# Bias rows of picked heads by indirect transfer, and the expert layer's bias on VectorE

## The edit

The zero-padded tile and the memset that clears it are gone. In b, the four bias rows are loaded to all partitions (4 KB on each), and VectorE adds each, times its gate, with four chained operations. In d, GpSimd fetches for each token the query-bias row and the output-bias row of its two heads with indirect transfers; the query-bias rows are turned by TensorE into the accumulator that the picked queries are added to, and the output-bias rows are added by VectorE, times the gate, in a new step `d_bias`, ahead of `d_spread`. The steps `b_columns`, `b_bias` (TensorE), `d_one_hot` (TensorE, ScalarE) and `d_columns` (TensorE, ScalarE) leave the lists.

```diff
-        clear_keys zero_padding a_power/0 a_power/1 b_power/0 b_power/1 c_power/0 c_power/1 kan_power/0
-        kan_power/1 src_power/0 src_power/1 d_fill/0 d_fill/1 ff_power/0 f_fetch/0 ff_power/1 f_fetch/1
+        clear_keys a_power/0 a_power/1 b_power/0 b_power/1 c_power/0 c_power/1 kan_power/0 kan_power/1 src_power/0
+        d_fetch:0/0 d_fetch:1/0 src_power/1 d_fill/0 d_fetch:0/1 d_fetch:1/1 d_fill/1 ff_power/0 f_fetch/0
+        ff_power/1 f_fetch/1
...
-        NPAD = HD + 2 * 256 + T * (P + RANKS * P)
-        PAD = sb("zero_padded", [P, NPAD])
-        BQ, BE, BO = PAD[:, 0:HD], PAD[:, 128:384], PAD[:, 384:640]
-        gT = [PAD[:, 640 + t * P:640 + (t + 1) * P] for t in range(T)]
-        OHT = [PAD[:, 896 + t * 256:896 + (t + 1) * 256] for t in range(T)]
+        BE = sb("expert_bias_rows", [P, E0, 256])
...
-            sp.wait_ge(padding_zeroed, 1)
-            sp.dma_start(BE[0:E0, :], bias_e).then_inc(expert_bias_in, 16)
+            sp.dma_start(BE.rearrange("p e o -> p (e o)"), bias_e.rearrange("e o -> (e o)").partition_broadcast(P)
+                         ).then_inc(expert_bias_in, 16)
...
-            sp.dma_start(BQ[0:EA, :], bias_q).then_inc(biases_in, 16)
-            sp.dma_start(BO[0:EA, :], bias_o).then_inc(biases_in, 16)
...
-            def zero_padding():
-                nc.gpsimd.memset(PAD[:, :], 0.0).then_inc(padding_zeroed, 1)
...
+            def d_fetch(t, k):
+                pool.wait_ge(*heads_found.at(t, 1))
+                table, rows, n, fetched = ((bias_q, query_rows, HD, query_rows_fetched), (bias_o, picked_rows, 256, head_rows_fetched))[k]
+                for r in range(RANKS):
+                    nc.gpsimd.indirect_dma_start(rows[t][:, r * n:(r + 1) * n], None, table,
+                                                 bass.IndirectOffsetOnAxis(ap=heads[t][:, r:r + 1], axis=0)
+                                                 ).then_inc(fetched[t], 16)
...
-            def gate_columns(k, n):
-
-                def step(t):
-                    pe.wait_ge(*gates_ready.at(t, k))
-                    pe.transpose(PS[t][0:n, 3, 0:P], gates[t][:, 0:n], ident[:, :]).then_inc(gT_mm.sem, 1)
-                return step
-
-            def gate_bias(k, loaded, count, weights):
-                def step(t):
-                    pe.wait_ge(loaded, count)
-                    pe.wait_ge(*gT_ready.at(t, k))
-                    mm(PS[t][:, 3, 0:256], gT[t], weights).then_inc(bias_mm.sem, 1)
...
-                    pe.wait_ge(*bias_added.at(t, GATE_B))
+                    pe.wait_ge(*logits_copied.at(t, GATE_B))
...
-            def d_one_hot(t):
-                pe.wait_ge(*oh_ready.at(t, 1))
+            def d_picked(t):
                 pe.wait_ge(*kd_ready.at(t, 1))
+                pe.wait_ge(query_rows_fetched[t], 16 * RANKS)
                 for r in range(RANKS):
-                    last = pe.transpose(PS[t][0:EA, 2, r * P:(r + 1) * P], OH[t][:, r, :], ident[:, :])
-                last.then_inc(oht_mm.sem, 1)
-
-            def d_columns(t):
-
-                pe.wait_ge(*head_gates.at(t, 1))
-                pe.transpose(PS[t][0:EA, 3, 0:P], gates[t][:, 0:EA], ident[:, :]).then_inc(dgt_mm.sem, 1)
-
-            def d_picked(t):
-                pe.wait_ge(biases_in, 32)
-                pe.wait_ge(*oht_ready.at(t, 1))
-                pe.wait_ge(*picked.at(t, 2))
-                mm(PS[t][:, 2, 0:RANKS * P], BQ, OHT[t], True, False)
-                for r in range(RANKS):
-                    last = mm(PS[t][:, 2, r * P:(r + 1) * P], QS[t][:, r, :], ident[:, :], False, r == RANKS - 1)
+                    mm(PS[t][:, 2, r * P:(r + 1) * P], query_rows[t][:, r * HD:(r + 1) * HD], ident[:, :], True, False)
+                    pe.wait_ge(*picked.at(t, 2))
+                    last = mm(PS[t][:, 2, r * P:(r + 1) * P], QS[t][:, r, :], ident[:, :], False, True)
...
-                    pe.wait_ge(*dgt_ready.at(t, 1))
+                    pe.wait_ge(*vd_ready.at(t, 1))
...
-                    pe.wait_ge(biases_in, 32)
-                    mm(PS[t][:, 0, 0:256], gT[t], BO, True, False)
...
-                    last = mm(PS[t][:, 0, 0:256], ET[t][:, e, :], o_w[:, e, :], False, e == EA - 1)
+                    last = mm(PS[t][:, 0, 0:256], ET[t][:, e, :], o_w[:, e, :], e == 0, e == EA - 1)
...
-            def d_one_hot(t):
-                act.wait_ge(*oht_mm.at(t, 1))
-                nc.scalar.activation(OHT[t][0:EA, :], PS[t][0:EA, 2, 0:RANKS * P], ACT.Copy).then_inc(oht_ready.sem, 1)
-
-            def d_columns(t):
-                act.wait_ge(*dgt_mm.at(t, 1))
-                nc.scalar.activation(gT[t][0:EA, :], PS[t][0:EA, 3, 0:P], ACT.Copy).then_inc(dgt_ready.sem, 1)
...
+                v.tensor_copy(heads[t][:, :], topi[t][:, 0:RANKS]).then_inc(heads_found.sem, 1)
...
-            def gate_columns(k, n):
-                def step(t):
-                    dve.wait_ge(*gT_mm.at(t, k))
-                    v.tensor_copy(gT[t][0:n, :], PS[t][0:n, 3, 0:P]).then_inc(gT_ready.sem, 1)
-                return step
-
             def b_bias(t):
                 dve.wait_ge(*down_added.at(t, 1))
-                dve.wait_ge(*bias_mm.at(t, GATE_B))
-                v.tensor_tensor(X[t][:, :], X[t][:, :], PS[t][:, 3, 0:256], ALU.add).then_inc(bias_added.sem, 1)
+                dve.wait_ge(expert_bias_in, 16)
+                for e in range(E0):
+                    ins = v.scalar_tensor_tensor(X[t][:, :], BE[:, e, :], gates[t][:, e:e + 1], X[t][:, :], ALU.mult, ALU.add)
+                    if e < E0 - 1:
+                        keep(t, ins)
+                        settle(t)
+                ins.then_inc(bias_added.sem, 1)
...
-                dve.wait_ge(*oh_gates.at(t, 1))
-                v.tensor_tensor(gates[t][:, 0:EA], OHG[t][:, 0, :], OHG[t][:, 1, :], ALU.add).then_inc(head_gates.sem, 1)
...
+            def d_bias(t):
+                dve.wait_ge(head_rows_fetched[t], 16 * RANKS)
+                for r in range(RANKS):
+                    settle(t)
+                    keep(t, v.scalar_tensor_tensor(QR[t][:, :], picked_rows[t][:, r * 256:(r + 1) * 256], gw[t][:, r:r + 1],
+                                                   QR[t][:, :], ALU.mult, ALU.add))
```

More of the change, by code:

```diff
@@ L98 @@
         first_idle keys_a fold_a a_turn/0 a_scores/0 a_turn/1 values_a a_probs/0 a_scores/1 a_values/0 keys_c
[L99 to L112, removed]
@@ L113 @@
-        f_gate/1 f_up:0/1 f_up:1/1 f_down:2/0 f_down:3/0 f_up:2/1 f_down:0/1 f_down:1/1 f_down:4/0 f_down:2/1
-        f_down:3/1 f_down:5/0 f_down:4/1 f_up:3/1 f_down:5/1 f_down:6/0 f_down:6/1 f_down:7/1 f_down:7/0
-        f_down:8/0 f_down:8/1
+        a_probs/1 values_c b_turn/0 a_values/1 b_gate/0 up:0/0 up:1/0 down:0/0 b_turn/1 up:2/0 b_gate/1 up:3/0
+        down:1/0 down:2/0 down:3/0 up:0/1 up:1/1 c_turn/0 down:0/1 c_query/0 up:2/1 c_scores:0/0 c_scores:1/0
+        up:3/1 c_probs:0/0 c_scores:2/0 down:1/1 down:2/1 down:3/1 c_probs:1/0 c_scores:3/0 c_residual/0
@@ new lines @@
+        c_probs:2/0 c_values:0/0 c_values:1/0 c_turn/1 c_probs:3/0 c_query/1 c_values:2/0 c_values:3/0 c_result/0
+        c_scores:0/1 c_scores:1/1 c_probs:0/1 kan_turn/0 c_scores:2/1 c_probs:1/1 c_scores:3/1 c_residual/1
+        c_values:0/1 c_values:1/1 c_probs:2/1 kan_base/0 c_probs:3/1 c_values:2/1 c_values:3/1 kan_mm:0/0
+        c_result/1 kan_mm_lower:0/0 kan_mm:1/0 kan_mm_lower:1/0 kan_turn/1 kan_idle:0/0 kan_idle:0/1 kan_idle:1/0
+        d_turn/0 kan_base/1 d_values_gate/0 d_keys/0 d_query:0/0 d_query:1/0 kan_mm:0/1 kan_mm_lower:0/1
@@ new lines @@
+        kan_mm:1/1 kan_mm_lower:1/1 d_picked/0 kan_idle:1/1 d_turn/1 d_rel:0/0 d_rel:1/0 d_values_gate/1
+        d_query:0/1 d_keys/1 d_query:1/1 d_scores/0 scores_idle:0/0 d_picked/1 d_probs:0/0 d_probs:1/0
+        d_values:0/0 d_rel:0/1 d_rel:1/1 d_values:1/0 d_scores/1 heads_idle:0/0 d_heads:0/0 d_heads:1/0 d_sum:0/0
+        d_sum:1/0 d_probs:0/1 scores_idle:0/1 d_probs:1/1 d_values:0/1 heads_idle:0/1 f_turn/0 d_values:1/1
+        f_gate/0 f_up:0/0 d_heads:0/1 f_up:1/0 d_heads:1/1 d_sum:0/1 d_sum:1/1 f_up:2/0 f_down:0/0 f_up:3/0
@@ L116 @@
+        f_turn/1 f_down:1/0 f_gate/1 f_up:0/1 f_up:1/1 f_down:2/0 f_down:3/0 f_up:2/1 f_down:0/1 f_down:1/1
+        f_down:4/0 f_down:2/1 f_down:3/1 f_down:5/0 f_down:4/1 f_up:3/1 f_down:5/1 f_down:6/0 f_down:6/1
+        f_down:7/1 f_down:7/0 f_down:8/0 f_down:8/1
     """,
@@ L119 @@
         a_factor/0 a_values/0 b_stats/0 a_factor/1 b_norm/0 values_c a_values/1 b_gate/0 b_stats/1 b_depth/0
[L120 to L132, removed]
+        b_best/0 b_spread/0 b_norm/1 down:0/0 b_bias/0 b_gate/1 down:1/0 down:2/0 down:3/0 c_stats/0 b_best/1
@@ new lines @@
+        c_norm/0 b_depth/1 b_spread/1 spline_less:0 spline_upper:0 spline_less:1 spline_upper:1 c_scores:0/0
+        c_scores:1/0 spline_lower:0 down:0/1 spline_lower:1 b_bias/1 c_scores:2/0 spline_less:2 spline_less:3
```

(47 more changed lines are left out.)

## The computation

```python
def _L0_ffn_ref(...):                                   # b: four experts
    dense_w = jnp.zeros((T, E)).at[jnp.arange(T)[:, None], top_idx].set(w_top)
    hid = jax.nn.relu(jnp.einsum('td,edh->teh', xf, ew1) + eb1[None, :, :])
    y = jnp.einsum('teh,ehd->ted', hid, ew2) + eb2[None, :, :]
    out = jnp.einsum('te,ted->td', dense_w, y)

def _moa(...):                                          # d: 2 of 8 heads for each token
    gates = _topk_gates(x @ gate_w, KA)
    q = (jnp.einsum('bsd,edh->bseh', x, q_w) + q_b) * HD ** (-0.5)
    scores = jnp.einsum('bqeh,bkh->beqk', q, k)
    rel_s = jnp.einsum('bqeh,rh->beqr', q, rel_table)
    ...
    out = jnp.einsum('bqeh,ehd,bqe->bqd', ctx, o_w, gates)
    return out + jnp.einsum('bqe,ed->bqd', gates, o_b)
```

## Baseline

| what | value |
|---|---|
| time, median of 3 (lowest, highest) | 164.01 us (162.33, 180.93) |
| the profiled execution's own time | 162.11 us |
| its span, slowest core (all cores) | 160.4 us (159.1 to 160.4) |
| granted TensorE clock, all cores | 0.995 to 1.0 of 2.4 GHz |
| TensorE matmuls busy | 149.3 us (93%) |
| VectorE busy | 104.7 us (65%) |
| ScalarE busy | 64.4 us (40%) |
| GpSimd busy | 15.6 us (10%) |
| chain that ended last, by engine | PE 77%, DMA 7%, ACT 6%, DVE 4%, issue 2% |

### Its profile

How to read it: one execution, slowest core, us unless ns; L and a number is a source line. 1 busy time by engine, 2 the same in 40 slices (tenths; PEclk the granted TensorE clock), 3 DMA queues, 4 the chain that set the end, 5 groups by cost and what they waited for, 6 DMA issues and landing times.

```text
span 160.4 us, 2637 instructions; the slowest of 8 cores (159.1 to 160.4 us)
## 1 busy us (share of the span) xinstructions
PE 149.3 (93%) x884; PEld 122.6 (76%) x884; DVE 104.7 (65%) x326; ACT 64.4 (40%) x205; POOL 15.6 (10%) x28
## 2 busy tenths in 40 slices
PE   6989999999999988789999998999979999999991
PEld 6658899979978853457876786578858989998880
DVE  0073575126948596898779986778354585768994
ACT  3015133953555353895048003147136250482020
POOL 8120110001000010100110001000001051310000
PEclk9999999999999999999999999999999999999999
DMA  4999999999580599300000000111200011020001
GB/s 113 242 295 294 215 298 358 335 343 331 223 267 3 137 274 254 124 0 0 6 0 0 0 0 0 67 39 64 46 3 0 6 33 33 0 69 0 0 0 65
DMA packets 6436, 18.19 MB, mean 113 GB/s; under 512 B 772, under 2 KB 2968, under 8 KB 6040
## 3 DMA queue, kind: packets, MB, share of 16 engines
q1 hardware_dynamic: 5512, 16.73, 34.9%
q10 hardware_dynamic: 720, 0.79, 1.7%
q0 software_dynamic: 192, 0.52, 1.1%
HBM read 17.25 MB, written 0.79 MB: 112 GB/s over the span
## 4 chain that ended last, share of the span: by engine, by line
PE 77%; DMA 7%; ACT 6%; DVE 4%; issue 2%; ACTq 1%; DVEq 0%; SPq 0%; POOL 0%
PE psum L529 72%; DMA x_loaded<-in_x_in 4%; DMA room_late_tile<-rel_rows 2%; PE psum L554 2%; DMA rel_rows<-room_late_tile 2%; PE psum L689 1%; ACT room_late_tile L1048 1%; ACT room_probs_tile L978 1%; DVE probs_columns_tile L1293 1%; ACT room_late_tile L1011 1%; PE psum L788 1%; ACT probs_columns_tile L986 1%; ACT room_late_tile L1060 1%; PE psum L807 1%; ACTq L1074 1%
## 5 line engine op out<-in xcount | busy, mean ns | idle before, releaser
L529 PE MATMUL psum<-normed_columns_tile,w_slot 128*128 128x128 f32 x256 | 30.9, 276 | 0.0
L529 PEld LDWEIGHTS psum<-normed_columns_tile,w_slot 128*128 128x128 f32 x256 | 30.2, 192 | 0.8 <-issue 0.5
L529 PE MATMUL psum<-w_slot,hidden_columns_tile 128*128 128x256 f32 x128 | 29.7, 381 | 0.3 <-issue 0.2
L529 PEld LDWEIGHTS psum<-w_slot,hidden_columns_tile 128*128 128x128 f32 x128 | 23.4, 190 | 4.4 <-issue 1.7
L956 ACT ACTIVATE hidden_columns_tile<-psum,packed_weights 128x128 f32<-128x128 f32 x64 | 17.9, 378 | 12.7 <-PE psum L529 12.6
L500 POOL TENSOR_TENSOR rstd_tile<-rstd_tile,minus_half 128x1 f32<-128x1 f32 (+1 forms) x12 | 6.9, 577 | 98.5 <-DVE rstd_tile L1115 98.5
L1458 DVE SCALAR_TENSOR_TENSOR residual_rows_tile<-psum,gates_tile,residual_rows_tile 128x256 f32<-128x256 f32 x30 | 13.8, 481 | 2.5 <-PE psum L529 1.8
L529 PE MATMUL psum<-spline_weights,room_late_tile 128*128 128x256 f32 x64 | 14.4, 381 | 0.0
L529 PEld LDWEIGHTS psum<-spline_weights,room_late_tile 128*128 128x128 f32 x64 | 12.0, 190 | 2.2 <-issue 0.6
L529 PE MATMUL psum<-packed_weights,normed_columns_tile 128*128 128x512 f32 (+3 forms) x40 | 10.8, 398 | 0.1
L978 ACT ACTIVATE room_probs_tile<-psum,neg_max_tile 128x256 f32<-128x256 f32 x16 | 7.4, 470 | 5.8 <-DVE neg_max_tile L1286 5.8
(11 more groups left out here) (181 smaller groups left out, 224.2 us busy)
## 6 DMA issues: line engine op xcount, KB each, us to landing
w_slot<-in_units SPq DMA_DIRECT2D x16, 512.0 KB, 11.2
packed_weights<-in_packed SPq DMA_DIRECT2D x1, 2711.5 KB, 26.0
spline_weights<-in_spline_w SPq DMA_DIRECT2D x2, 1024.0 KB, 22.6
first_weights<-in_opening SPq DMA_DIRECT2D x6, 128.0 KB, 5.7
packed_weights<-in_packed SPq DMA_DIRECT2D x1, 512.0 KB, 8.7
rel_rows<-room_late_tile SPq DMA_DIRECT2D x2, 256.0 KB, 2.3
bias_rows<-in_rows SPq DMA_DIRECT2D x1, 328.5 KB, 8.2
ctx_columns<-in_ctx_t ACTq DMA_DIRECT2D x2, 128.0 KB, 3.7
```

The lines of the kernel that those rows point to most:

```text
L529: return pe.matmul(o, a, b, start=start, stop=stop)
```

## Expected

TensorE was taken to bound most of the kernel, VectorE's picking and a DRAM round trip the picked heads. Gains of 1.1 and 0.4 us, about 1.5 us, less some 0.4 us for VectorE, gave 161.6 us, range 159.6 to 163.9.

## Measured

New time over old: 1.0185, so slower.

The kernel got slower: 165.41 us (median of 4, 164.53 to 166.73) against 163.31 us before (median of 162.33, 162.61, 164.01 and 180.93 us). The ratio to the kernel before is 1.0185, 95% interval 1.0132 to 1.0237, some 3.0 us. That lies above the range of the prediction, 159.6 to 163.9 us, and in the other direction from the gain that it expected.

The account below looks back on a forecast made before the run.

Parts of the forecast that it names:

- The expected gain: Whole kernel: about 1.5 us less, of which some 0.4 us is given back for VectorE.
- The step that failed: Load queue: the replicated bias adds 0.5 MB, some 1.7 us of the loads, with about 3 us to spare.
- The slower ending named in the prediction: Late tile 1 query-bias rows, VectorE's adds on both stages' path: 3 to 5 us more against 2.6 less; slower 0.09.
- TensorE's removed work: Both stages: four transposes and two bias products fewer per tile, 1.3 us a tile, 2.6 us in all.
- the 1.1 us of the expert stage: Expert stage: 1.1 us of removed TensorE work should be gained, since TensorE has no gap there.
- VectorE's longer bias step: Expert stage: tile 0's adds fall into idle time; tile 1's push its next maximum about 1 us, idle time behind.
- the output-bias product of tile 1: Head stage: of 1.5 us removed from TensorE, only this product's 0.4 us counts as gained.
- Tile 1's query rows: Head stage: fetched query-bias rows should land at about 106 us, half a microsecond ahead of tile 1's last pick.
- 2.8 us from issue to landing: Head stage: each indirect fetch takes 1.0 to 1.2 us of GpSimd and 2.8 us to land.

Follow-up runs that it names:

- the head part alone: Kernel before with only the picked heads' change (indirect fetches, bias rows added by VectorE), expert layer as before: 162.63 us against 162.42 us, ratio 1.0024.
- the expert layer's part alone: Kernel before with only the expert layer's change (replicated 512 KB load, four gated adds, no bias product): 164.91 us against 162.32 us, ratio 1.0113.

## Review

### Why the prediction was wrong

**The main cause.** The measured slowdown of 1.85% (about 3 us) comes from the 512 KB load that replicates the expert biases to all partitions. It stands in the queue ahead of the second expert's weights, which then land 2.4 to 4.8 us later on six of eight cores, and TensorE waits 2.1 to 3.8 us for them. This was shown both ways: with the bias loaded as 4 KB and everything else of the change kept, the kernel took 162.12 us against 162.32 us before (ratio 0.9982, 0.9947 to 1.0017), and the kernel before with only this load added, read by nothing, took 164.44 us (ratio 1.0162, 1.0082 to 1.0242). On the worst core the wait of 3.8 us also lowered TensorE's granted clock to 0.57 over the next 4 us, some 1.8 us more, and 1.8 us of its weights' delay of 4.8 us came from slower issuing by SyncE ahead of the load. The expected gain, which would have made up for a part, did not come either, for the two reasons given below.

**The step that failed.** The prediction put the load at "0.5 MB more, some 1.7 us of the loads, which have about 3 us to spare". Both numbers were wrong, and the second decided. It gives no row for the 3 us. Read from the landing of the transfer that is waited for, the slack was far smaller: the second expert's weights landed at 21.0 to 22.1 us and were wanted at 22.2 to 22.9 us, 0.2 to 1.7 us later. And their landing moved by 2.4 to 4.8 us on six cores and by 0.1 and 0.7 us on two, not by 1.7 us. That the slowest core before had no TensorE wait for these loads says only that the slack was not negative; two other cores already waited 0.26 us for the fourth expert's weights.

**The slower ending named in the prediction** was another: late query rows and VectorE's adds on the path, about 166 us. The time came near by luck. Both effects are there, but with the load made small they only ate up the gain and cost nothing over the kernel before.

**TensorE's removed work** was sized rightly at the source: 12 matmul records fewer, and on one of the two cores that were hardly touched 147.9 us busy against 149.45 us, where each record's duration overlaps the next one's. But the 1.1 us of the expert stage that "should be gained" were not. From the first expert product to the first spline product TensorE took 52.3 to 52.4 us before; with the load made small, on the cores where no weights were late, it took 52.4 us. Two terms ate the 1.1 us. The first is TensorE's stop ahead of its products at 33 us, which grew from 0.2 us to 0.6 us. These products wait for hidden columns, and ScalarE, busy 3.9 of the 4 us before, starts on them at the same time as before (31.8 us on core 5 both ways), so TensorE only arrives earlier and waits. This is argued from the timelines and was not tried. The other is tested:

**VectorE's longer bias step.** The prediction said that tile 1's adds push its next maximum by about 1 us, "with idle time behind it". The push was right, 1.1 us; the idle time was VectorE's own, and the path left it there. ScalarE takes the exponentials of that maximum ahead of the hidden columns that TensorE needs, so TensorE got a new wait of 0.54 us, 0.77 us from start to start. With one add instead of four, beside the small load, the wait went on all eight cores and the same stretch took 51.6 to 51.7 us on seven of them. So 1.1 us saved, less 0.4 us at 33 us, less 0.8 us here, is the nothing that was measured. The kernel with one add took 161.59 us against 162.42 us (ratio 0.9939, 0.9911 to 0.9967), a gain of 1.0 us. That is about what the prediction had summed for the whole change (1.5 less 0.4 us), but it needed both the load and three of the four adds away, and a kernel that leaves out three experts' bias.

**The head stage.** The prediction counted 0.4 us of gain, the output-bias product of tile 1, and that came: from the last layer's first expert product to the end every core took 36.9 to 37.1 us, before 37.4 to 37.7 us; with the small load it was 36.9 to 37.3 us. Ahead of it nothing was left over. New or longer waits stand there: 0.8 us for tile 1's normed rows, where TensorE had waited 0.5 us for ScalarE's copy of the one-hot, and 0.8 us for VectorE's spreading behind the added bias step, where it had been 0.2 us. Tile 1's query rows, expected half a microsecond ahead of the last pick, held TensorE for 0.2 to 1.1 us on five cores of the changed kernel, and for 0.3 to 0.9 us on all eight with the small load. The prediction counted 2.8 us from issue to landing; where the trace has the landing of the fetch that is waited for, it was 2.9 to 3.2 us in the changed kernel. With the head part alone in place the kernel took 162.63 us against 162.42 us (ratio 1.0024, 0.9998 to 1.005): nothing that can be measured.

**A middle way cost less.** With the load put behind the fourth expert's weights the waits for weights went, and the ratio was 1.0058 (1.0023 to 1.0094): on some cores the bias landed so late (7.2 us of VectorE's waiting) that it held TensorE for 2.1 us. The 512 KB cost less there, but not nothing. Part of the rest may be the query rows, for which TensorE waited 1.1 to 1.4 us on four cores of that run.

### What to carry to other kernels

Before a load is made larger or put ahead of others, read for each transfer behind it when it landed and when its first reader came, on every core; a list of waits without DMA in it does not tell 0.2 us of slack from 3 us. Work that is moved off the busiest engine onto one with idle time is free only if nothing queued behind it on that engine, or on the next one that reads it, feeds the busy engine. Work taken off the busiest engine is a gain only if what it waits for next comes earlier too. With eight cores the worst one counts: in the traced execution two cores kept their time and one took 5.4 us more.

### What the runs showed of the hardware

**The delay differs from core to core.** 512 KB in front moved the weights' landing by 0.1 to 4.8 us in the changed kernel. With the load added to the kernel before, four cores landed at 20.9 to 21.8 us and four at 24.4 to 24.6 us; with the expert layer's part alone the landings were spread from 21.0 to 26.2 us. The mean rate of the whole queue would give 1.7 us for all. All eight cores load at once, and each replicates the same 4 KB; which of the two makes the spread was not tried. The Trainium skill, in "DMA: Bandwidth & Descriptors" under "Queues, rings and completion order", says that a DMA engine takes the descriptors of one ring in order; the traces agree, since the later weights moved with the load and came in time on all cores but one, 0.2 us, when it was put behind them.

**A wait can be paid twice.** After a TensorE wait of 3.77 us with 1.06 us of matmuls in 4 us, the granted clock was 0.57 over the next 4 us and the second of the products there took 2.80 us instead of 1.73 us. After waits of 2.07 and 2.33 us on cores 1 and 7 it was 0.70 and 0.59 from 24 to 28 us, and the products behind them took 2.57 and 3.46 us from start to next start instead of 1.79 us. But after waits of 2.11, 2.13 and 2.16 us on cores 2, 3 and 5 it stayed at 1.00, as it did after the wait of 0.2 us. So of six waits of 2.1 to 3.8 us three cost clock as well, and their length alone does not tell which. The Trainium skill, in "TensorE: Matmul & The Clock Gate" under "What's actually happening", gives two levels for this clock, 1.2 and 2.4 GHz, the lower for an idle array; a mean of 0.57 over one stretch agrees with a stay mostly at the lower.

**An indirect transfer of 128 short rows** took 0.94 to 1.35 us of GpSimd. It landed 2.5 to 4.6 us after its issue began on core 7 of the changed kernel (median 2.9 us) and 2.6 to 3.6 us on core 4 (median 2.8 us), over rows of 512 and of 1,024 bytes.
